# Thirteen filler products instead of ten at the head of TensorE's program

**Profiler page.** One profiled execution on the slowest core, in us unless ns is written; L12 is line 12 of the kernel. 1 busy time (PEld: TensorE's weight loads), 2 busy tenths in 40 slices (PEclk: granted clock), 3 DMA queues, 4 the chain that ended last, 5 costly groups with the idle time before them and its releaser, 6 DMA issues.

```text
span 425.3 us, 7673 instructions
## 1 busy us (share of the span) xinstructions
PE 421.2 (99%) x2086; PEld 338.3 (80%) x2086; DVE 279.8 (66%) x538; ACT 187.7 (44%) x335; POOL 165.2 (39%) x323
## 2 busy tenths in 40 slices
PE   8999999999999999999999999999999999999997
PEld 6878888788888788887888887888878888878786
DVE  4886656756657656567566576565675665765676
ACT  6764344444444443444443444434444434444441
POOL 2644433433424424334334244343344343443320
PEclk9999999999999999999999999999999999999999
DMA  8434544433443324443334434243433344342324
GB/s 267 186 61 114 126 99 108 114 72 101 103 119 99 94 81 121 99 112 110 77 96 114 108 99 105 76 116 99 119 103 75 97 123 99 99 116 70 85 51 125
DMA packets 82088, 45.01 MB, mean 106 GB/s; under 512 B 68256, under 2 KB 68768, under 8 KB 81952
## 3 DMA queue, kind: packets, MB, share of 16 engines
q1 hardware_dynamic: 81792, 44.60, 40.4%
q10 hardware_dynamic: 288, 0.33, 0.3%
HBM read 20.00 MB, written 8.39 MB: 67 GB/s over the span
## 4 chain that ended last, share of the span: by engine, by line
PE 98%; DMA 1%; DVE 0%; issue 0%; DVEq 0%
PE p_gate L768 41%; PE p_val L768 41%; PE p_y L788 13%; DMA cond_norm_sb<-cond_norm 1%; PE p_gate L693 0%; PE p_y L678 0%; PE p_gate L699 0%; PE p_gate L705 0%; DVE y_sb L531 0%; PE p_val L746 0%; PE p_gate L746 0%; PE p_val L752 0%; PE p_gate L752 0%; PE p_val L705 0%; PE p_val L693 0%; PE p_val L699 0%
## 5 line engine op out<-in xcount | busy, mean ns | idle before, releaser
L625 DVE SCALAR_TENSOR_TENSOR h<-p_val,rstd,gelu 128x512 f32<-128x512 f32 x124 | 92.4, 745 | 127.6 <-PE p_val L768 126.7
L426 ACT ACTIVATE gelu<-p_gate,rstd 128x512 f32<-128x512 f32 x124 | 84.9, 684 | 141.9 <-PE p_gate L768 134.7
L299 POOL TENSOR_TENSOR mean_sq_eps<-mean_sq,rms_eps 128x1 f32<-128x1 f32 x64 | 12.2, 191 | 235.0 <-ACT squares L360 235.0
L372 ACT ACTIVATE q<-q_rounded 128x1024 bf16<-128x1024 f32 x63 | 66.6, 1058 | 79.2 <-DVE q_rounded L592 79.2
L768 PE MATMUL p_gate<-up_hi,a_lo 128*128 128x512 f32 x248 | 80.6, 406 | 0.0
L768 PE MATMUL p_val<-up_hi,a_hi 128*128 128x512 f32 x248 | 78.2, 396 | 0.0
L768 PE MATMUL p_val<-up_hi,a_lo 128*128 128x512 f32 x248 | 78.1, 396 | 0.0
L768 PE MATMUL p_val<-up_lo,a_hi 128*128 128x512 f32 x248 | 78.1, 396 | 0.0
L768 PE MATMUL p_gate<-up_lo,a_hi 128*128 128x512 f32 x248 | 78.1, 395 | 0.0
L768 PE MATMUL p_gate<-up_hi,a_hi 128*128 128x512 f32 x248 | 78.1, 395 | 0.0
L578 DVE TENSOR_REDUCE h_max<-h 128x1 f32<-128x1024 f32 x63 | 76.5, 1214 | 1.2
(11 more groups left out here) (87 smaller groups left out, 252.4 us busy)
## 6 DMA issues: line engine op xcount, KB each, us to landing
xt_in<-x_t SPq DMA_DIRECT2D x32, 256.0 KB, 2.8
x_all<-x SPq DMA_DIRECT2D x32, 256.0 KB, 2.9
out<-y_sb SPq DMA_DIRECT2D x31, 256.0 KB, 2.0
up_raw<-up_w_t SPq DMA_DIRECT2D x7, 256.0 KB, 5.4
down_raw<-down_w_t SPq DMA_DIRECT2D x1, 1024.0 KB, 7.9
q_t<-q SPq DMA_TRANSPOSE x63, 3.1
up_raw<-up_w_t ACTq DMA_DIRECT2D x1, 256.0 KB, 3.1
out<-y_sb SPq DMA_DIRECT2D x1, 128.0 KB, 2.0
```

Source lines behind the costliest of these rows:

```text
L299: pool.tensor_tensor(mean_sq_eps[:, j:j + 1], mean_sq[:, j:j + 1], rms_eps[:, :], ALU.add).then_inc(pool_step, 1)
L372: act.activation(q[j % 2][:, :], q_rounded[j % 2][:, :], ACT.Copy, bias=-ROUND).then_inc(q_ready, 1)
L426: act.activation(gelu[c][:, :], p_gate[c][:, :], ACT.Gelu, scale=rstd[:, j:j + 1]).then_inc(gelu_done, 1)
L625: nc.vector.scalar_tensor_tensor(h[s][:, c * W:(c + 1) * W], p_val[c][:, :], rstd[:, j:j + 1], gelu[c][:, :], op0=ALU.mult, op1=ALU.mult). ...
```

**Starting point.**

| what | value |
|---|---|
| time, median of 3 runs | 426.82 us (426.65 to 427.75) |
| the profiled execution's own time | 427.15 us |
| its span in the profile | 425.3 us |
| TensorE (PE) busy | 421.2 us, 99% of the span |
| VectorE (DVE) busy | 279.8 us, 66% |
| ScalarE (ACT) busy | 187.7 us, 44% |
| GpSimd (POOL) busy | 165.2 us, 39% |
| chain of work that ended last | PE 98%, DMA 1% |

**Computes.**

```python
scale = cond @ norm_w.T + 1.0                      # (32, 256): the "scale products"
ms = jnp.mean(x * x, axis=-1, keepdims=True)
h = x * (scale[:, None, :] * jax.lax.rsqrt(ms + EPS))
u = h @ up_w.T                                     # 256 -> 2 x 1024
val, gate = jnp.split(u, 2, axis=-1)
h = val * jax.nn.gelu(gate, approximate=False)
hq = act_quant(h)                                  # 8-bit steps, a scale per token
wq = weight_quant(down_w)                          # -1, 0, 1 times one scale
y = hq @ wq.T                                      # 1024 -> 256
return y + x
```

**Change tried.** The first call of `keep_busy`, ahead of the wait for the conditioning data, issues 13 products instead of 10. Each is 128x128 times 128x256, bfloat16, into a bank that nobody reads before it is written again. The second call, of six, is as it was.

```diff
-            keep_busy(10)
+            keep_busy(13)
             pe.wait_ge(cond_norm_in, 16)
             for k in range(KD):
                 rows = slice(k * C, (k + 1) * C)
```

**Outcome.** Run time stayed within half a per cent, down by 0.19%.

The kernel after took 426.66 us against 427.53 us for the kernel before (medians of 20 executions each). The ratio is 0.9981, with a 95% interval of 0.9975 to 0.9987: a small gain, just under 0.2%. One of the twenty executions of the kernel after took 1080.04 us; it was disturbed and is left out of the ratio. The other nineteen lie between 426.35 and 426.84 us, those of the kernel before between 426.49 and 428.28 us. So the fastest executions are nearly equally fast; what has gone is the upper part of the scatter. In a later set of executions the difference was smaller: 426.76 us (ten executions) against 427.01 us (nineteen), ratio 0.9991 (0.9981 to 1.0001), an interval that holds 1.

The account below looks back on a forecast made before the run. TensorE was taken as the bound from end to end; an earlier clock could save 1.5 us, cut by feeds to at most 0.8 us, less VectorE's share. Weighing a rise in part of the executions gave 426.4 us, range 425.6 to 427.3.

Parts of the forecast that it names:

- TensorE bounds the kernel, and a shift at the start reaches the end: Whole kernel: TensorE busy 421.2 of 425.3 us, 98% of the chain; a shift reaches the end unless a later wait absorbs it.
- busy VectorE would take some back between 20 and 30 us: From 20 to 30 us: heavily used VectorE takes back part of the at most 0.8 us arriving; no size given.
- Closing the idle time delays the scale products by about 0.1 us at no cost: Before the scale products: start at about 3.55 instead of 3.48 us, costing little or nothing; first activations waited 0.30 us for tokens.
- The clock may rise some 3 us earlier: TensorE's start: without the hole, eight products between 5.5 and 8.7 us could each save 0.19 us, 1.5 us together.
- an early rise in only part of the executions: TensorE's clock at the start: an earlier rise weighed in part of the executions, giving the forecast of 426.4 us.
- The doubt that the slow scale products would keep the clock down: Scale products at the start: still slow within the run of work, they may alone keep the clock down; then nothing changes.
- Feeds let at most 0.8 us through: Second weight part's split (about 6.35 us) and first p_val bank's release (13.05 us, taken up 13.84) limit the gain to 0.8 us.
- that read to end at 13.05 us: First p_val bank: VectorE frees it at 13.05 us, where TensorE before the change takes it up at 13.84 us.
- the number of products alone: Follow-ups' rival, at the kernel's head: the number of products, not the closed hole, raises the clock; no chance given.
- Data that lands earlier: Follow-ups' rival, at the kernel's start: data landed earlier in one profile than in the other; no chance given.

**Why the prediction was right, and where it was off.**

The main cause of the measured gain is TensorE's clock, which rises earlier when the wait for the conditioning data is filled. With ten filler products ahead and data that landed 2.7 us after its issue, TensorE sat idle for 0.40 us before the scale products, the small ones that need this data, and its clock stayed at 1.2 GHz until about 8.5 us. With thirteen and data as late as that, there was no idle time there, and the clock was at 2.4 GHz by 4.8 us; the last group of products started 0.46 us earlier (421.35 to 420.89 us), and that execution took 426.77 instead of 427.15 us. The other profile of thirteen (rise by 3.6 us, last group 0.77 us earlier, 426.46 us) had data that landed 0.8 us earlier, so its gain isn't that of the products alone. Over all executions the median fell from 427.53 to 426.66 us. What the executions show, with those above 427.2 us counted as late:

| first call, idle time, second call | conditioning data, issue to landing | rise in its profile | that execution | late executions |
|---|---|---|---|---|
| ten, 0.40 us idle, six (before) | 2.7 us | 8.5 us | 427.15 us | 39 of 64 |
| ten, none, six (before, second profile) | 1.9 us | 5 us | 426.51 us | (the same kernel) |
| thirteen, none, six (after) | 1.9 us | 3.6 us | 426.46 us | 0 of 29 |
| thirteen, none, six (after, second profile) | 2.7 us | 4.8 us | 426.77 us | (the same kernel) |
| ten, 0.36 us idle, nine | 2.6 us | 8.1 us | 427.42 us | 4 of 10 |
| nine, started at 1.75 us, none, six | 2.7 us | 8.3 us | 427.27 us | 3 of 10 |
| five, 1.54 us idle, six | 2.8 us | 9.1 us | 427.62 us | 8 of 10 |
| thirteen, none; 1.10 us idle instead of the six | 2.6 us | 3.7 us, fell, rose after 10 us | 428.28 us | 7 of 10 |

The limit of 427.2 us was set with the times known, just above the highest execution of the changed kernel (427.17 us); with 427.0 us the counts are 43 of 64 and 2 of 29.

Compare rows with a late landing, 2.6 or 2.7 us: with ten products and the idle time the clock rose at 8.5 and 8.1 us, with thirteen from 0.78 us on and no idle time at 4.8 and 3.7 us. The second row shows that the program isn't what decides: the unchanged kernel, in an execution whose conditioning data landed early enough to leave no idle time, had an early clock and nearly the time of the changed kernel at the same landing (426.51 and 426.46 us). By these rows the extra products help in the executions with a late landing. The three executions with a rise at or before 5 us took 426.46 to 426.77 us; all with a later or a lost one took 427.15 us or more.

Point by point:

- **TensorE bounds the kernel, and a shift at the start reaches the end: right.** In the first pair of profiles the shift was 0.78 us at the third tile and 0.77 us at the last products, and the execution was 0.69 us shorter. The prediction feared that busy VectorE would take some back between 20 and 30 us; it took nothing.
- **Closing the idle time delays the scale products by about 0.1 us at no cost: right.** With the data as late as before they started at 3.64 instead of 3.48 us, and the first activations still waited 0.18 us for the tokens. In the other profile of the changed kernel they started at 3.57 us and even ended earlier, since the clock had risen just before them.
- **The clock may rise some 3 us earlier: right in kind, wrong in its certainty and size.** It rose 4.9 us earlier in the first pair of profiles, and 3.7 us earlier with equal landings. The prediction weighed an early rise in only part of the executions; none of the 29 of the changed kernel was late. The doubt that the slow scale products would keep the clock down was answered: in the second profile of the changed kernel they ran at the slow pace (0.64 us), and the clock rose right behind them, at 4.8 us.
- **Feeds let at most 0.8 us through: right for the profiled executions, 0.77 and 0.46 us.** In the first pair TensorE was 1.18 us ahead at the first p_val product, and lost about 0.4 us at the second column block, where it waits for VectorE to read out the p_val bank. The prediction took that read to end at 13.05 us; weights that landed 0.2 us earlier let it end sooner, at about 12.8 us. In the second profile of the changed kernel, with the weights as late as before, it ended at 13.07 us, TensorE's lead fell from 0.96 to 0.56 us there, and 0.46 us reached the end.
- **The size of the median's change was off, and the near hit of the time is partly luck.** The forecast of 426.4 us missed 426.66 us by little because two errors offset each other: the start was put 0.71 us too low, and the step from it at 0.4 us where 0.87 us was measured. The kernel before was taken at 426.82 us from three executions, two of them early ones; over twenty it was 427.53 us. The term that was mis-sized is how often the kernel before pays for the late clock: in 39 of 64 executions. The prediction read the one landing in its trace, 2.7 us after the issue, as the kernel's own. How often differs from one set of executions to the next (15 of 20, 15 of 25, 9 of 19), and with it the gain: 0.87 us in the first, and 0.25 us, with a ratio of 0.9991 (0.9981 to 1.0001), in the last.

The rivals: the number of products alone is ruled out as the cause, since with the three put behind the idle time four of ten executions were late, and with them in front none of 29 (the two were not timed in the same set). Data that lands earlier is a part of the same mechanism where it is the conditioning data, and in one profile it did make the kernel before early (426.51 us); but it can't be the whole. With data and weights nearly as late as before (the first split of a weight part, up_hi, started at 4.10 against 4.08 us) the changed kernel took 426.77 against 427.15 us. And with five products in front, which run out at 2.0 us, ahead of the earliest landing seen at 2.6 us, none of ten executions was at or below 426.90 us, against eight of the 25 of the kernel before that were timed beside it.

What stays open: closing the idle time by starting later (nine products from 1.75 us) gave 427.04 us, ratio 0.9994 (0.9983 to 1.0004), which is not told apart from before. Its profile had no idle time before the scale products, and still a rise at 8.3 us. So how much of the gain is the closed gap and how much the amount of work since 0.78 us isn't separated further than this. Nor do the profiles account for the whole median gain of 0.87 us: 40 of the 64 executions of the kernel before took longer than its slower profile of 427.15 us, up to 428.28 us, and none of those was profiled. That their clock rose later still is likely, as the run with five products suggests (rise at 9.1 us, 427.62 us), but not shown.

The Trainium skill, in "TensorE: Matmul & The Clock Gate" under "What's actually happening", says that the window in which the chip judges TensorE's activity runs freely and does not start anew with a kernel, so the rise comes at another moment from one execution to the next, by ±500 ns. The traces agree that it moves, 3.6 and 4.8 us for the kernel with thirteen products, but for the kernel with ten it lay at 5 and 8.5 us, much further apart than the page's figure.

**What to carry to other kernels.**

Where TensorE sets the end, look at the lengths of equal products in the first ten microseconds: a stretch at half pace that ends late is worth filling, and the hole to fill is the one in front of the first wait on a landing. Fill up to the late landings (here 2.6 to 2.8 us after the issue in six profiles, 1.9 us in two), not to the early ones: the 0.1 to 0.2 us by which the extra products delayed the scale products cost nothing here, because their consumer waited for other data anyway. Before comparing two profiles, see whether their data landed alike. And expect less than the clock gives (here, with equal landings, 0.96 us became 0.46 us), and a gain that appears only in those executions that were late before: compare distributions over twenty executions, not three.

**What the runs showed of the hardware.**

The clock can also fall after short idle times. In the execution of 428.28 us, without the six products behind the scale products, TensorE was idle for 1.10 and for 0.73 us between products; then the granted clock went from 1.00 to 0.50, and it came back after 10 us. The Trainium skill, in "TensorE: Matmul & The Clock Gate" under "HAM oscillation — how this bites in real kernels", tells of a clock that falls in waits of about 3 to 5 us between groups of products. This trace agrees that the clock falls to half, 0.50, but here two shorter waits, under 2 us together, went before it.

The granted clock in the profile read 1.00 over stretches in which two 512-column products took 0.85 us (6 to 8 us of the kernel before: PEclk is the third number from the right). It showed 0.50 only after a fall within the execution. At the start of a kernel the lengths of equal products have to be read instead.

```profile
6.00:8.00 2.00, 2.00 (x6) 1.38 (x6) 2.00 (x5) 1.36 (x3) 0.00 (x0) 1.00 1.00 296
```
